# Two FFN stacks in a software pipeline: the last two iterations written out, with only the steps whose position exists

## The chip, the core and the metric

The kernel runs on one core of a Trainium2 chip. Its engines are TensorE (PE in the profile; its weight loads are PEld), VectorE (DVE), ScalarE (ACT), GpSimd (POOL) and SyncE (SP), which here only issues DMAs. Each has its own stream of instructions, and they meet through semaphores. The metric is the device time of one execution in microseconds.

## What is computed

```python
x = x + 0.5 * ffn_stack(layernorm(x))      # phase 0
x = x + recurrent_attention(layernorm(x))  # tanh state recurrence over 1024 steps
x = x + 0.5 * ffn_stack(layernorm(x))      # phase 1, same weights
# ffn_stack, DEPTH = 6, on x of (2, 1024, 128):
for i in range(DEPTH):
    x = attn_layer(shift_tokens(x), Wqkv[i], q_scale[i], k_scale[i], Wo[i]) + x
    x = ffn_layer(shift_tokens(x), ln_g[i], ln_b[i], W1[i], b1[i], W2[i], b2[i]) + x
```

`attn_layer` projects to q, k and v (16 heads of 64), normalises q and k, rotates them, attends within a window of 32 and the window ahead of it, and projects back. `ffn_layer` is a layernorm, a gated GELU of width 341 and a projection back. All is float32.

## The kernel before

A stack ("phase") works on positions: 128 tokens of both batch rows b = 0, 1. A layer has 8 positions (`POS`), a stack 6 layers, so `ITERS` is 48 iterations. Every engine has an order written out by hand (`PE_ORDER`, `ACT_ORDER`, `DVE_ORDER`, `POOL_ORDER`, `SP_ORDER`, lines 41 to 60), whose entries are (step, b, ahead): in iteration n the step works on position n + ahead. With ahead 2 run xcopy, the projections q, k, v, their squares, the rotation products (`rot`), the sums (`sum`), the norm chain (`chain`), `rtab`, `vout` and `save`. With ahead 1 run the adds and norm products of POOL (`add`, `nrm`), the transposes (`turn`, with `tout` to take them out), `score`, `max`, `exp`, `prob`, `pturn`, `pout`, `pv`, and `oout` for b = 0. With ahead 0 run `oout` for b = 1 and the chain from the output projection to the end of the layer: `wo`, `res`, `cent`, `csq`, `var`, `eps`, `pow`, `diag`, `bc`, `xn`, `xb`, then three cuts of `up`, `gelu`, `g`, then `down` and `xres`. `DEEP` is 2.

`prologue(order)` writes out what must run before iteration 0. Then each engine loops over all 48 iterations. PE, ACT and DVE loop over pairs of layers (`l2`), with a written-out body for the even layer (half 0) and one for the odd (half 1), each in a loop of 8; POOL and SP loop over layers and positions. Iteration 46 so does the ahead-2 steps for a position 48, and iteration 47 the ahead-1 steps for position 48 and the ahead-2 steps for position 49. Neither position exists, and nothing uses what those steps make. After the loops `phase_over` waits for every step's last signal, and then `xres` is copied out, transposed back (L758) and added into `x_in` (L1201). Phase 1 is written out again after the recurrence.

In the trace these steps are: `wo` L619, `cent` L624, `var` L631, `bc` L636, `up` L645, `down` L654, `turn` L552, projections L541, `score` L565 and L572, `pturn` L584, `pv` L602 (PE); `res` and `xres` L1021, `eps` L1031, `xn` L1036, `g` L1042, `max` L1001 and L1002, `prob` L1008 to L1010, `rot` L976 (DVE); `exp` L810, `xb` L841, `gelu` L846 (ACT); `add` L431, `nrm` L439, `pow` L444 (POOL).

## Time and profile before

| | |
|---|---|
| median of 3 runs | 5230.49 us (5227.07 to 5232.9) |
| the profiled execution, its own time | 5231.83 us |
| its span | 5229.9 us |
| busy share of the span | PE 82%, DVE 90%, ACT 70%, POOL 47% |
| phase 0 | to about 1766 us |
| recurrence | about 1766 to 3472 us |
| phase 1 | to the end |

A time in the rows is the microsecond from the start of the span. A square bracket gives the idle time of the engine ahead of the instruction and what ended it; "issue" is idle time for which the profile shows no wait. PEclk is the granted clock of TensorE as a share of 2.4 GHz, so 0.50 is 1.2 GHz.

### The profile page before, as it was taken

How to read it: one execution, taken by the hardware profiler on the slowest of the kernel's cores; microseconds unless marked ns; L12 is line 12 of the kernel's file. 1: busy time of each engine (PE TensorE's matmuls, PEld its weight loads, DVE VectorE, ACT ScalarE, POOL GpSimd, SP SyncE). 2: the span in 40 equal slices, each digit the busy share in tenths (PEclk: the TensorE clock that was granted, in tenths of full speed). 3: DMA queues.
4: the chain of work that ended last, by engine and by line, in shares of the span. 5: the costliest groups of instructions: out<-in, count | busy, mean ns of one | idle time of the engine just before them, and what ended most of it. 6: DMA issues, size and time to landing. Idle time of an engine off the chain costs nothing.

```text
span 5229.9 us, 199479 instructions
## 1 busy us (share of the span) xinstructions
PE 4267.3 (82%) x63995; PEld 2892.6 (55%) x63995; DVE 4701.0 (90%) x18196; ACT 3681.0 (70%) x8186; POOL 2480.1 (47%) x3033
## 2 busy tenths in 40 slices
PE   6999999999999735555555555559999999999998
PEld 4666667666766413333333333336666666666666
DVE  6989889898989579999999999968989898989898
ACT  4666666666666548888888888846766666666666
POOL 4656555555555113333333333325556555555554
PEclk8999999999999855555555555569999999999999
DMA  4333433334333121111111111114333433343433
GB/s 126 91 106 89 109 101 88 105 96 116 87 105 96 47 56 46 46 46 46 46 43 44 45 46 46 46 34 113 96 104 86 118 96 105 87 115 96 109 89 88
DMA packets 236535, 425.15 MB, mean 81 GB/s; under 512 B 66554, under 2 KB 89936, under 8 KB 234644
## 3 DMA queue, kind: packets, MB, share of 16 engines
q1 hardware_dynamic: 236436, 423.68, 30.0%
q8 instruction: 80, 1.31, 0.1%
q14 instruction: 19, 0.16, 0.0%
HBM read 313.20 MB, written 110.36 MB: 81 GB/s over the span
## 4 chain that ended last, share of the span: by engine, by line
DVE 27%; PE 26%; issue 6%; ACT 2%; DVEq 2%; POOL 1%; POOLq 0%; ACTq 0%
DVE arena L1119 16%; PE rings L541 8%; DVE arena L1126 6%; PE rings L552 3%; PE psM L619 3%; PE psX L572 3%; PE psX L602 2%; DVE arena L1010 2%; PE psM L645 2%; PE psM L654 1%; DVE arena L976 1%; DVE arena L1008 1%; PE rings L584 1%; DVEq L1118 1%; PE psX L565 1%
## 5 line engine op out<-in xcount | busy, mean ns | idle before, releaser
L892 ACT ACTIVATE arena<-arena 128x32 f32<-128x32 f32 x4096 | 1318.7, 322 | 262.2 <-DVE arena L1126 241.9
L431 POOL TENSOR_TENSOR arena<-arena 128x512 f32<-128x512 f32 x784 | 976.0, 1274 | 891.9 <-DVE arena L976 891.9
L976 DVE TENSOR_TENSOR arena<-rings,rope_tab 128x512 f32<-128x512 f32 x1600 | 992.7, 682 | 206.7 <-ACT arena L786 205.1
L541 PE MATMUL rings<-wqkv,arena 128*128 (+1 forms) x2400 | 1168.7, 610 | 10.4 <-ACT xres L765 7.2
L439 POOL TENSOR_TENSOR arena<-arena 128x1024 f32<-128x1024 f32 x392 | 738.2, 1904 | 592.6 <-DVE arena L949 592.3
L765 ACT ACTIVATE arena<-rings 128x512 f32<-128x512 f32 x815 | 447.4, 599 | 565.9 <-PE rings L552 463.2
L493 POOL TENSOR_TENSOR arena<-arena 128x128 f32<-128x128 f32 x1024 | 441.3, 431 | 646.7 <-ACT arena L892 636.8
L786 ACT ACTIVATE arena<-rings 128x512 f32<-128x512 f32 x800 | 478.0, 597 | 262.4 <-PE rings L541 250.3
L702 PE MATMUL rings<-arena 4*128 (+1 forms) x516 | 313.2, 708 | 393.4 <-DMA arena<-kq_dram 382.9
L541 PEld LDWEIGHTS rings<-wqkv,arena 128*128 128x128 f32 x2400 | 415.0, 191 | 333.7 <-issue 303.8
L702 PE MATMUL psM<-arena 4*128 (+1 forms) x516 | 312.4, 707 | 301.9 <-DVE arena L1126 301.9
L1119 DVE SCALAR_TENSOR_TENSOR arena<-arena,rings 128x33 f32<-128x33 f32 x2049 | 486.5, 237 | 16.4 <-DVEq L1139 0.7
L1126 DVE SCALAR_TENSOR_TENSOR arena<-rings,arena 128x32 f32<-128x32 f32 x2048 | 500.5, 244 | 0.0
L1126 DVE SCALAR_TENSOR_TENSOR arena<-psM,arena 128x32 f32<-128x32 f32 x2048 | 499.0, 244 | 0.0
L984 DVE TENSOR_REDUCE arena<-arena 128x16 f32<-128x1024 f32 x400 | 474.9, 1205 | 14.2 <-ACT arena L786 14.2
L1119 DVE SCALAR_TENSOR_TENSOR arena<-arena,psM 128x33 f32<-128x33 f32 x2048 | 482.0, 235 | 0.0
L602 PEld LDWEIGHTS psX<-arena 64*64 64x64 f32 x25088 | 391.7, 135 | 121.8 <-issue 121.7
L602 PE MATMUL psX<-arena 64*64 64x32 f32 x25088 | 408.8, 220 | 44.9 <-issue 18.5
L552 PE MATMUL rings<-ident,arena 128*128 128x128 f32 x3136 | 416.0, 276 | 22.2 <-POOL arena L439 18.0
L552 PEld LDWEIGHTS rings<-ident,arena 128*128 128x128 f32 x3136 | 362.2, 142 | 66.8 <-POOL arena L439 19.6
L619 PE MATMUL psM<-arena,wo 128*128 128x256 f32 x1536 | 359.5, 388 | 17.1 <-issue 11.7
L702 PEld LDWEIGHTS rings<-arena 4*128 4x128 f32 x516 | 128.1, 307 | 409.0 <-issue 371.1
(130 smaller groups left out, 7516.3 us busy)
## 6 DMA issues: line engine op xcount, KB each, us to landing
arena<-v_dram SPq DMA_DIRECT2D x784, 256.0 KB, 4.8
v_dram<-v_al SPq DMA_DIRECT2D x200, 512.0 KB, 2.9
arena<-kq_dram SPq DMA_DIRECT2D x516, 128.0 KB, 2.5
wqkv<-in_ffn_Wqkv SPq DMA_DIRECT2D x13, 1536.0 KB
wo<-in_ffn_Wo SPq DMA_DIRECT2D x52, 128.0 KB
w<-in_ffn_W SPq DMA_DIRECT2D x13, 341.0 KB
kq_dram<-arena SPq DMA_DIRECT2D x64, 64.0 KB, 2.0
arena<-kq_dram SPq DMA_DIRECT2D x129, 16.0 KB
```

Of the source, the lines that this page charges most:

```text
L431: ins = pool.tensor_tensor(dst[:, :, a:a + h], dst[:, :, a:a + h], src[:, :, h - a:DH - a], ALU.add)
L439: pool.tensor_tensor(z, z, rn[:, at:at + HEADS].unsqueeze(2).broadcast_to([P, HEADS, DH]), ALU.mult).then_inc(done[f"nrm_{'qk'[t]}", b], 1)
L541: pe.matmul(bank if name != "v" else bank.rearrange("p (k d) -> p k d", d=DH), xs[:, b, :], w, start=True, stop=True).then_inc(done[name, ...
L552: ins = pe.transpose(bank[:, j * P:(j + 1) * P], turned[:, b, at:at + P], ident[:, :])
L602: ins = pe.matmul(psX[odd * DH:(odd + 1) * DH, at:at + WIN], v_win[e * DH:(e + 1) * DH, b, w, k * DH:(k + 1) * DH], pT[e * DH:(e + 1) * DH ...
L619: ins = pe.matmul(y_ps, wo[:, half, c, :], oT[:, c, :, :], start=(c == 0), stop=(c == PAIRS - 1))
L702: pe.matmul(key_banks[k][:, :, 0:RN], spread[:, :], kq_in[:, bass.ds(it % 2, 1), k * PAIR * STEP:(k + 1) * PAIR * STEP], start=True, stop= ...
L786: act.activation(squares[:, b, at:at + BANK], bank_of(name, b, ph, i, n, c)[:, :], ACT.Square).then_inc(done[f"sq_{name}", b], 1)
L892: act.activation(hist[:, s, g, 0:RN], arg[:, g, :], ACT.Tanh, scale=betas[:, s // BLOCK, 0, s % BLOCK, g:g + 1]).then_inc(state, 1)
L976: ins = dv.tensor_tensor(dst[:, b, at:at + BANK].rearrange("p (h d) -> p h d", d=DH), src, tab, ALU.mult)
L1119: dv.scalar_tensor_tensor(out=spent[:, g, :], in0=hist[:, (s - 1) % UNROLL, g, :], scalar=betas[:, s // BLOCK, 1, s % BLOCK, g:g + 1], in1 ...
L1126: dv.scalar_tensor_tensor(out=arg[:, g, :], in0=key(s, g, RN), scalar=nd[:, g:g + 1], in1=hist[:, (s - 1) % UNROLL, g, 0:RN], op0=ALU.mult ...
```

## The change

`epilogue(order, iters)` lists, for the last two iterations, the entries whose position exists: iteration 46 keeps ahead 0 and 1, iteration 47 keeps ahead 0 only. All loops end two iterations earlier. For PE, ACT and DVE the pair loop now runs twice (layers 0 to 3); layer 4 stands behind it as a loop of 8 of its own, layer 5 as a loop of 6, and then the epilogue in straight line with constant positions. POOL has one loop of 46 in place of two nested ones. SP runs five layers in the loop, then the last one with 6 passes; it no longer loads layer 0's weights again in the last layer of phase 1. The waits that counted on the steps that are gone (semaphore counts, the bank of a step that no longer exists, `xres` waiting for `xcopy` of the next position) are taken along.

```diff
+def epilogue(order, iters):
+
+    return [(name, b, n + ahead, n) for n in range(iters - DEEP, iters) for name, b, ahead in order if n + ahead < iters]
...
         def count(name, b, ph, i, k=None):
 
             per = PER.get(name, 1)
-            return i * per + ((ITERS + AHEAD[name, b]) * ph * per + (per if k is None else k) + BEGIN)
+            return i * per + (ITERS * ph * per + (per if k is None else k) + BEGIN)
...
+                    if passes == POS or ph + 1 < phases:
+                        load_layer((l + 1) % layers, (l + 1) % 2)
+                    with sp.Fori(0, passes) as p:
                         for name, b, ahead in SP_ORDER:
                             steps[name](ph, l * POS + p + ahead, b)
+
+                with sp.Fori(0, layers - 1) as l:
+                    layer(l, POS)
+                layer(layers - 1, POS - DEEP)
+                for name, b, i, _ in epilogue(SP_ORDER, ITERS):
+                    steps[name](ph, i, b)
...
-                with pe.Fori(0, layers // 2) as l2:
+                def layer(l2, half, passes):
+                    with pe.Fori(0, passes) as p:
+                        n = l2 * (2 * POS) + p + half * POS
+                        ring_now[0] = len(RING_FIRST)
+                        for name, b, ahead in PE_ORDER:
+                            steps[name](ph, n + ahead, b, n, half)
+
+                with pe.Fori(0, layers // 2 - 1) as l2:
                     for half in range(2):
-                        with pe.Fori(0, POS) as p:
-                            n = l2 * (2 * POS) + p + half * POS
-                            ring_now[0] = len(RING_FIRST)
-                            for name, b, ahead in PE_ORDER:
-                                steps[name](ph, n + ahead, b, n, half)
+                        layer(l2, half, POS)
+                layer(layers // 2 - 1, 0, POS)
+                layer(layers // 2 - 1, 1, POS - DEEP)
+                for name, b, i, n in epilogue(PE_ORDER, ITERS):
+                    if name in EMPTIES:
+                        ring_now[0] = len(RING_FIRST) + RING_STEPS.index((name, b))
+                    steps[name](ph, i, b, n, 1)
...
             def down(ph, i, _, half, n):
                 await_(dv, "down", 0, ph, i)
-                await_(dv, "xcopy", 0, ph, i + 1)
+                if not (isinstance(i, int) and i + 1 == ITERS):
+                    await_(dv, "xcopy", 0, ph, i + 1)
                 residual(xres, xmid, psM[1], i).then_inc(done["xres", 0], 1)
```

ACT and DVE are split in the same way as PE.

How it moves instructions, at three places. First PE, from the second half of the loop's last body to the transposes back. Before, projections (L541) and attention of positions that do not exist stand in the loop up to its end:

```order
L584 MATMUL rings<-ident,arena 128x128 x8
L645 MATMUL psM<-arena,w 85x256 x2
L602 MATMUL psX<-arena 64x32 x64
L654 MATMUL psM<-gT,w 128x256 x3
L748 REGISTER_ALU
L748 COMPARE_AND_BRANCH
L746 REGISTER_ALU
L746 COMPARE_AND_BRANCH
L758 MATMUL rings<-ident,arena 128x128 x16
```

In the changed kernel the written-out iteration 47 on PE is the following (L639 is `wo`, L644 `cent`, L651 `var`, L656 `bc`, L665 `up`, L674 `down`, L787 the transposes back):

```order
L622 MATMUL psX<-arena 64x32 x64
L674 MATMUL psM<-gT,w 128x256 x3
L639 MATMUL psM<-arena,wo 128x256 x8
L644 MATMUL psM<-xmid,center 128x256
L651 MATMUL psM<-mean_col,arena 128x1 x2
L656 MATMUL psM<-arena,ones 128x256
L665 MATMUL psM<-arena,w 128x256 x4
L665 MATMUL psM<-arena,w 85x256 x2
L674 MATMUL psM<-gT,w 128x256 x3
L787 MATMUL rings<-ident,arena 128x128 x16
```

No projection, transpose, score or `pv` is left in it.

Second DVE, at the same place. Before, the end of the last body, with the norm chain's last step, `rot` (L976) and then `xres` (L1021):

```order
L948 TENSOR_TENSOR nt<-nt 128x64
L938 REGISTER_ALU
L949 SCALAR_TENSOR_TENSOR arena<-nt 128x64
L976 TENSOR_TENSOR arena<-rings,rope_tab 128x512 x4
L1021 TENSOR_TENSOR xres<-psM,xmid 64x2x128 x2
L1192 REGISTER_ALU
L1192 COMPARE_AND_BRANCH
L1190 REGISTER_ALU
L1190 COMPARE_AND_BRANCH
L1201 SCALAR_TENSOR_TENSOR x_in<-rings,x_in 128x512 x4
```

After, all of DVE's iteration 47 (L1057 `res` and `xres`, L1067 `eps`, L1072 `xn`, L1078 `g`):

```order
L1057 TENSOR_TENSOR xmid<-psM,xres 64x2x128 x2
L1067 TENSOR_SCALAR arena<-psM 128x2
L1072 TENSOR_TENSOR arena<-psM,arena 128x256
L1078 SCALAR_TENSOR_TENSOR gT<-psM,cols,arena 128x256 x2
L1078 SCALAR_TENSOR_TENSOR gT<-psM,cols,arena 85x256
L1057 TENSOR_TENSOR xres<-psM,xmid 64x2x128 x2
L1247 SCALAR_TENSOR_TENSOR x_in<-rings,x_in 128x512 x4
```

Only the tail of the position's own chain is left on DVE.

Third ACT, around the first `exp` of a body. Before, in the even layers' body, it follows the copies without a table load (that body has its load at its head, row L765 ACT_TABLE_LOAD):

```order
L765 ACTIVATE kT<-kT 128x8x32
L765 ACTIVATE kT<-rings 128x4x128 x2
L765 ACTIVATE arena<-rings 128x512 x2
L810 ACTIVATE arena<-arena 128x1024
L841 ACTIVATE arena<-arena,cols 128x256
```

After, in the body of layer 4, which is an even layer too:

```order
L794 ACTIVATE kT<-kT 128x8x32
L794 ACTIVATE kT<-rings 128x4x128 x2
L794 ACTIVATE arena<-rings 128x512 x2
L839 ACT_TABLE_LOAD
L839 ACTIVATE arena<-arena 128x1024
```

In that body the load moved from the head to the place ahead of `exp`, where the odd layers' body has had it before.

## Rows read from the trace of the kernel before

**Rows 1.** The page: its first line, span and instructions.

```profile
span 5229.9 us, 199479 instructions
```

**Rows 2.** Timeline, DVE, phase 0 end: start us, length us, engine, line, op.

```profile
1689.74 0.86 DVE L1021 TENSOR_TENSOR xmid<-psM,xres 64x256 f32 x2
...
1723.82 0.86 DVE L1021 TENSOR_TENSOR xmid<-psM,xres 64x256 f32 x2
...
1756.08 0.85 DVE L1021 TENSOR_TENSOR xres<-psM,xmid 64x256 f32 x2
```

**Rows 3.** Timeline, PE, in the last loop iteration of phase 0.

```profile
1719.61 3.62 PE L619 MATMUL psM<-arena,wo 128*128 128x256 f32 x16
...
1725.65 0.59 PE L624 MATMUL psM<-xmid,center 128*128 x2
...
1732.71 1.04 PE L552 MATMUL rings<-ident,arena 128*128 128x128 f32 x8
...
1739.06 1.03 PE L645 MATMUL psM<-arena,w 128*128 128x256 f32 x4
...
1749.56 2.07 PE L602 MATMUL psX<-arena 64*64 64x32 f32 x128 [0.17 <-issue]
...
1751.56 1.56 PE L654 MATMUL psM<-gT,w 128*128 128x256 f32 x6
```

**Rows 4.** Timeline, the other engines, in the same iteration.

```profile
1728.71 0.71 POOL L444 TENSOR_TENSOR arena<-arena,root_exp 128x2 f32<-128x2 f32 x1
...
1729.37 1.91 POOL L439 TENSOR_TENSOR arena<-arena 128x1024 f32<-128x1024 f32 x1
...
1734.43 0.41 DVE L1036 TENSOR_TENSOR arena<-psM,arena 128x256 f32<-128x256 f32 x1
...
1734.51 1.28 ACT L810 ACT_TABLE_LOAD   x1
...
1740.83 1.23 DVE L1002 TENSOR_TENSOR arena<-psX,arena 128x1024 f32<-128x1024 f32 x1
...
1743.31 1.06 ACT L810 ACTIVATE arena<-arena 128x1024 f32<-128x1024 f32 x1
...
1745.68 0.47 ACT L846 ACTIVATE arena<-psM,cols 128x256 f32<-128x256 f32 x1
```

**Rows 5.** Timeline, DVE: `res` of iterations around the loops' changes of layer.

```profile
371.29 0.86 DVE L1021 TENSOR_TENSOR xmid<-psM,xres 64x256 f32 x2
...
408.12 0.86 DVE L1021 TENSOR_TENSOR xmid<-psM,xres 64x256 f32 x2
...
1168.22 0.86 DVE L1021 TENSOR_TENSOR xmid<-psM,xres 64x256 f32 x2
...
1207.97 0.86 DVE L1021 TENSOR_TENSOR xmid<-psM,xres 64x256 f32 x2 [5.71 <-PE psM L619]
...
1246.15 0.86 DVE L1021 TENSOR_TENSOR xmid<-psM,xres 64x256 f32 x2
...
3828.86 0.86 DVE L1021 TENSOR_TENSOR xmid<-psM,xres 64x256 f32 x2
...
3867.71 0.86 DVE L1021 TENSOR_TENSOR xmid<-psM,xres 64x256 f32 x2
...
4627.71 0.86 DVE L1021 TENSOR_TENSOR xmid<-psM,xres 64x256 f32 x2
...
4666.36 0.86 DVE L1021 TENSOR_TENSOR xmid<-psM,xres 64x256 f32 x2 [4.63 <-PE psM L619]
...
4702.60 0.86 DVE L1021 TENSOR_TENSOR xmid<-psM,xres 64x256 f32 x2
...
4736.47 0.86 DVE L1021 TENSOR_TENSOR xmid<-psM,xres 64x256 f32 x2
```

**Rows 6.** Timeline, PE: output projection of phase 0's first iteration.

```profile
88.81 6.37 PE L619 MATMUL psM<-arena,wo 128*128 128x256 f32 x16 [1.21 <-ACT arena L765]
```

**Rows 7.** Windows: us, PE, PEld, DVE, ACT, POOL busy, PEclk, DMA, GB/s.

```profile
88.00:90.00 2.00, 1.19 (x3) 1.04 (x4) 0.00 (x0) 0.97 (x2) 2.00 (x2) 0.50 0.70 164
```

More of the change, by code:

```diff
@@ L279, in phase_over @@
         def phase_over(eng, ph, with_fin=True):
-            for (name, b), ahead in AHEAD.items():
-                await_(eng, name, b, ph, ITERS - 1 + ahead)
+            for name, b in AHEAD:
+                await_(eng, name, b, ph, ITERS - 1)
             if with_fin:
@@ L398, in _, with layer @@
                     steps[name](ph, i, b)
-                with sp.Fori(0, layers) as l:
+                def layer(l, passes):
                     await_(sp, "down", 0, ph, l * POS - 1)
                     sp.wait_ge(in_w, loads_of(ph, l))
-                    load_layer((l + 1) % layers, (l + 1) % 2)
-                    with sp.Fori(0, POS) as p:
+                    if passes == POS or ph + 1 < phases:
+                        load_layer((l + 1) % layers, (l + 1) % 2)
+                    with sp.Fori(0, passes) as p:
                         for name, b, ahead in SP_ORDER:
                             steps[name](ph, l * POS + p + ahead, b)
+                with sp.Fori(0, layers - 1) as l:
[3 more added lines that the diff above has]
+                    steps[name](ph, i, b)
             sp.wait_ge(fin, 2 * phases - 1)
@@ L504, in _ @@
                     steps[name](ph, i, b)
-                with pool.Fori(0, layers) as l:
-                    with pool.Fori(0, POS) as p:
-                        for name, b, ahead in POOL_ORDER:
-                            steps[name](ph, l * POS + p + ahead, b)
+                with pool.Fori(0, ITERS - DEEP) as n:
+                    for name, b, ahead in POOL_ORDER:
+                        steps[name](ph, n + ahead, b)
+                for name, b, i, _ in epilogue(POOL_ORDER, ITERS):
+                    steps[name](ph, i, b)
         @block.tensor
@@ L524, in bank_for @@
                     at = k - len(RING_FIRST)
-                    name, b = RING_STEPS[at - 2]
-                    i = n + (AHEAD[name, b] - (1 if at < 2 else 0))
+                    back = 2
+                    while True:
+                        name, b = RING_STEPS[(at - back) % len(RING_STEPS)]
+                        i = n + (AHEAD[name, b] - (back - at + len(RING_STEPS) - 1) // len(RING_STEPS))
+                        if not isinstance(i, int) or i < ITERS:
+                            break
+                        back += 2
                     for e in EMPTIES[name]:
@@ L800, in tout @@
                     copy(kT[:, b, :, 0:WIN], kT[:, b, :, P:P + WIN]).then_inc(tail_copied[b], 1)
[L801 removed]
+                    act.wait_ge(tail_copied[b], i + (ITERS * ph + 1))
                 for c in range(2):
@@ L918, in _, with layer @@
                     steps[name](ph, i, b, 0, None)
-                with act.Fori(0, layers // 2) as l2:
-                    for half in range(2):
-                        with act.Fori(0, POS) as p:
-                            n = l2 * (2 * POS) + p + half * POS
-                            for name, b, ahead in ACT_ORDER:
-                                steps[name](ph, n + ahead, b, half, n)
+                def layer(l2, half, passes):
+                    with act.Fori(0, passes) as p:
+                        n = l2 * (2 * POS) + p + half * POS
+                        for name, b, ahead in ACT_ORDER:
+                            steps[name](ph, n + ahead, b, half, n)
+                with act.Fori(0, layers // 2 - 1) as l2:
+                    for half in range(2):
+                        layer(l2, half, POS)
+                layer(layers // 2 - 1, 0, POS)
+                layer(layers // 2 - 1, 1, POS - DEEP)
+                for name, b, i, n in epilogue(ACT_ORDER, ITERS):
+                    steps[name](ph, i, b, 1, n)
                 phase_over(act, ph, with_fin=False)
@@ L1189, in _, with layer @@
                     base += LINKS.get(name, 0)
-                with dv.Fori(0, layers // 2) as l2:
-                    for half in range(2):
-                        with dv.Fori(0, POS) as p:
-                            n = l2 * (2 * POS) + p + half * POS
-                            for name, b, ahead in DVE_ORDER:
-                                run(name, b, ph, n + ahead, half, n, n * links_n + (base + links_at[name, b]))
-                chain[0], chain[1] = base + ITERS * links_n, 0
+                def layer(l2, half, passes):
+                    with dv.Fori(0, passes) as p:
+                        n = l2 * (2 * POS) + p + half * POS
+                        for name, b, ahead in DVE_ORDER:
+                            run(name, b, ph, n + ahead, half, n, n * links_n + (base + links_at[name, b]))
+                with dv.Fori(0, layers // 2 - 1) as l2:
+                    for half in range(2):
+                        layer(l2, half, POS)
+                layer(layers // 2 - 1, 0, POS)
+                layer(layers // 2 - 1, 1, POS - DEEP)
+                base += (ITERS - DEEP) * links_n
+                for name, b, i, n in epilogue(DVE_ORDER, ITERS):
+                    run(name, b, ph, i, 1, n, base)
+                    base += LINKS.get(name, 0)
+                chain[0], chain[1] = base, 0
                 phase_over(dv, ph, with_fin=False)
```

1 line of the change is left out of this document (removed).

## The prediction, made before the changed kernel had run

> **What bounds the kernel now.** I read the shares of the page first, then DVE's timeline over both stacks, then the last iteration of a stack on all engines. The span is 5229.9 us [rows 1]; the profiled execution took 5231.83 us, the median of the runs is 5230.49. Each stack runs 48 iterations of almost equal length, and `res` of DVE is a good clock for them: from iteration 46 to 47 it takes 1723.82 - 1689.74 = 34.08 us [rows 2]. In the last iteration all engines still do the full round, half of it for positions that do not exist. PE has done its last matmul at 1751.56 + 1.56 = 1753.12 [rows 3], yet `xres`, for which the rest of the program waits, starts at 1756.08 and ends at 1756.93 [rows 2], because DVE first finishes the norm chain and `rot` of position 49. From `wo` at 1719.61 [rows 3] to that end are 37.3 us. So with the work for absent positions gone, the tail becomes a chain of waits from engine to engine, and this chain has to be worked out.
>
> **Iteration 46, which keeps ahead 0 and 1.** Its critical path is the attention of position 47. I use the same steps one iteration later in the trace, counted from `wo` at 1719.61. POOL ends the last `nrm` at 1729.37 + 1.91 = 1731.28 [rows 4]; nothing that feeds it is removed. The transpose for it starts at 1732.71 [rows 3], 1.4 us late, because PE had other work ahead of it; part of that is projections, and I take 0.8 us back. The table load and the first `exp` then follow as now (1734.51 [rows 4]). `max` of b = 1 ends at 1740.83 + 1.23 = 1742.06, and its `exp` starts at 1743.31 [rows 4], 1.25 us late, because ACT first squares the k of a position two ahead. That is 1.2 us back, and some 0.6 us more comes from the sums and `rot` that no longer stand between DVE's steps. Together 2.6 us. From there to the next `wo` the path is latency (`prob`, `pturn`, `pout`, `pv` of 2.07 us [rows 3], `oout`) and stays. DVE is relieved of about half its work, but that is not worth half an iteration: POOL's `nrm` and the chain behind it set the pace. So 34.08 becomes 31.5 us.
>
> **Iteration 47, which keeps ahead 0.** This is the pure chain. `wo` 3.62, `res` 0.86, `cent` 0.59, `csq` with its copy about 0.75, `var` and `bc` each like `cent` 0.6, `eps` 0.15, `pow` 0.71, `diag` about 0.7, `xn` 0.41, `xb` 0.5, `up` 1.03, `gelu` 0.47, `g` about 0.47, the third `up` again 1.03, `gelu` and `g` 0.85, `down` 1.56, `xres` 0.85 [rows 2 to 4]; where I write "about" the step is a pair of short instructions of the size of those in [rows 4]. The sum is 15.7 us. There are 18 hand-overs between engines; `xres` to PE and back in this trace shows 0.05 to 0.3 us each, I take 0.15, so 2.7 us. That makes 18.4 us in place of 37.3: 18.9 us less. No table load stands in it, since `gelu` of iteration 46 left the right table. Both iterations: 21.5 us per stack, if TensorE keeps its clock and the code is there when it is wanted.
>
> **TensorE's clock.** It will not keep it, I think. In the first iteration of phase 0 `wo` took 6.37 us in place of 3.62 [rows 3, 6], at a granted clock of 0.50 [rows 7], after a stretch in which PE had worked with gaps, waiting for ACT and for its own code. The new iteration 47 is of that kind: after `wo` PE has three short steps in 9 us. At 1.2 GHz the steps behind `wo` cost 5.4 us more (`cent`, `var` and `bc` 0.6 each, two `up` 1.0 each, `down` 1.6), `wo` 2.75 more, and the end of iteration 46 (`pturn`, `pv` 2.07) about 2. The bounds are 0 and 10.2 us; I take 5.0 us, the part behind `wo`, since `wo` itself follows `pv` and `down`, which keep PE busy.
>
> **Code that is run for the first time.** Entering a body that stands next in line costs PE time. From iteration 7 to 8 to 9, an even layer into an odd one for the first time: `res` to `res` is 408.12 - 371.29 = 36.83 in phase 0 and 3867.71 - 3828.86 = 38.85 in phase 1 [rows 5], 2.75 and 4.77 over the plain 34.08. The epilogue is such an entry, with projections left out, and PE has slack in it while it waits. So 0 to 4.8 us; I take 2.0.
>
> **The jump back that goes.** The pair loop jumped back to its head at iterations 16 and 32. At 32 that cost, in phase 0, (1207.97 - 1168.22) - 34.08 = 5.67 and (1246.15 - 1207.97) - 33.87 = 4.31, together 10.0; in phase 1 4666.36 - 4627.71 and 4702.60 - 4666.36 give 4.57 + 2.37 = 6.9 [rows 5]. The idle time ahead of these `res` is a wait for `wo`. Now layer 4 stands in line behind layer 3, and I price it as the entry above: 2.75 and 4.77. So 7.2 and 2.2 us are saved, 9.4 in all, between 0 and 9.4. The entry into layer 5 was in line before and stays.
>
> The Trainium skill, "Runtime: NRT & Kernel Launch", section "Instruction fetch mechanics", says that code is prefetched strictly in sequence, that a crossing into the next block is mostly hidden, and that a taken branch out of the window stalls the engine. The second half agrees with the rows, the first does not: entries in line cost 2.75 and 4.77 us. By its rule the epilogue and layer 4 would cost nothing, and the sum below would come to 5184 instead of 5195.
>
> **The table load of layer 4.** Even layers ran at 4736.47 - 4702.60 = 33.87 us [rows 5], odd ones at 34.08 [rows 2]. The difference is where ACT loads the table for `exp`: at the head of the even body, behind other waits, but right ahead of `exp` in the odd one (1.28 us, [rows 4]), where DVE waits for it. The new body of layer 4 has it ahead of `exp`. 8 iterations by 0.21 are 1.7 us per stack, 3.4 in all. If the difference had another cause, this is 0.
>
> **Edits at nothing.** POOL's loop of 46 in place of two nested ones and SP's split loops: POOL is idle half of the time, SP only issues. The dropped weight load of layer 0 in phase 1 (it started near iteration 40) had no one waiting for it; if it disturbed transfers, a few tenths are gained. `phase_over` waits for the same signals, the last of them is `xres` as before. The recurrence between the stacks is not touched.
>
> **The sum.** 2 x (-21.5 + 5.0 + 2.0) = -29.0; the jump -9.4; the table load +3.4. Together -35.0 us, from 5231.8 to 5196.8 on the profiled execution, and from the median of 5230.5 to 5195.5 us.
>
> **Rivals.** (a) TensorE keeps 2.4 GHz in both iterations, for instance since matmuls follow each other closely enough. Then the 5.0 go: -45, 5185.5 us. For it: in the last iteration before, `wo` took the short 3.62 us [rows 3] right behind the end of the attention. Against it: [rows 6, 7]. (b) The epilogue runs cold from end to end: 10.2 us for the clock and 4.8 for the code in each stack, and the jump saves half. 2 x (-21.5 + 15.0) - 4.7 + 3.4 = -14.3, 5216 us. For it: the prologue, which is straight code with the same gaps, shows both. Against it: iteration 46 has little idle PE time. (c) The tail was hidden: something that the chain does not show, such as a late semaphore of `save` or `win`, ends each stack at nearly the old time. Then only small terms are left, 5228 us. Against it: DVE is busy without a gap up to `xres`, and nobody but ACT, which waits for it, starts behind. (d) Slower: the new bodies lie in PE's instruction memory so that one block has to be fetched anew in every pass. Layers 4 and 5 make 14 passes per stack, 28 in all. The time decides at 35 / 28 = 1.25 us a pass, and a stall of the size of an entry, 2.75 us, makes 77 us: 5195.5 + 77 = 5272. Against it: the same bodies ran in steady iterations without such stalls in both halves and both stacks; only their addresses change.
>
> **Chances.** The forecast, with its mix of half clock and partly hidden code, 0.55; (a) 0.15; (b) 0.20; (c) 0.05; (d) 0.05. The measurement can tell about 0.2%, 10 us, from no change. The forecast, (a) and nearly all of (b) are faster than 5220: 0.88. A tail of (b) with (c) is within 0.2%: 0.07. (d) is slower: 0.05. For the range, the low end takes the forecast with neither clock nor code cost, -29.0 - 14.0 - 9.4 + 3.4 = -49, and a little for waits that I priced too high: 5178. The high end takes in the middle of (b): 5218.
>
> **What would show it.** In the changed profile: `res` of iteration 46 to `res` of iteration 47 near 31.5 us and the `wo` of 47 to the end of `xres` near 23 us, with `up` and `down` at twice their length and PEclk at 0.50 there; `exp` of b = 1 directly behind `max`; `res` to `res` into iteration 32 near 37 to 39 us once, with no second slow iteration behind it; layer 4 at 34.05 and not 33.87. The prediction is wrong if iteration 46 stays at 34 us, if `wo` of iteration 47 takes 6.4 us in both stacks, or if plain passes of layers 4 and 5 are longer than 34.1 us.

## The result: 55 us saved where 35 were forecast

| | us |
|---|---|
| before, median of 4 runs | 5228.83 (5227.07 to 5232.9) |
| changed, median of 4 runs | 5173.63 (5171.25 to 5178.59) |
| ratio | 0.989, 95% interval 0.9878 to 0.9902 |
| forecast | 5195.5, range 5178 to 5218 |

The change saves 55 us where 35 were forecast, and the time lies 4 us below the range. The direction was right, the size was not. The profiled execution took 5171.25 us, 60.6 less than the one before; it was the fastest of its four, so the parts below add up to 5 us more than the medians give.

From the page of the changed kernel: span, busy shares, and the queue that fetches TensorE's code.

```profile
span 5169.4 us, 195748 instructions
...
PE 4199.9 (81%) x62771; PEld 2848.6 (55%) x62771; DVE 4616.7 (89%) x18044; ACT 3628.5 (70%) x8096; POOL 2437.1 (47%) x3001
...
q8 instruction: 87, 1.43, 0.1%
```

The span is 60.5 us shorter. `q8` moves code in packets of 16384 bytes (1.43 MB over 87). It is TensorE's: with 64 instructions more on TensorE (an experiment below) it has 88 packets, with more on ScalarE alone still 87. Before there were 80: more code is fetched and yet the kernel is faster.

DVE's `res` of the changed kernel (L1057 now), the counterpart of [rows 2, 5]: the start of iterations 32 and 33, then 46 and 47 of phase 0, then 8 and 9, 32 and 33, 46 and 47 of phase 1.

```profile
1199.13 0.86 DVE L1057 TENSOR_TENSOR xmid<-psM,xres 64x256 f32 x2
...
1236.53 0.86 DVE L1057 TENSOR_TENSOR xmid<-psM,xres 64x256 f32 x2
...
1683.41 0.86 DVE L1057 TENSOR_TENSOR xmid<-psM,xres 64x256 f32<-64x256 f32 x2
...
1714.90 0.86 DVE L1057 TENSOR_TENSOR xmid<-psM,xres 64x256 f32<-64x256 f32 x2 [2.62 <-PE psM L639]
...
3798.31 0.86 DVE L1057 TENSOR_TENSOR xmid<-psM,xres 64x256 f32 x2
...
3832.36 0.86 DVE L1057 TENSOR_TENSOR xmid<-psM,xres 64x256 f32 x2
...
4620.43 0.86 DVE L1057 TENSOR_TENSOR xmid<-psM,xres 64x256 f32 x2
...
4659.46 0.86 DVE L1057 TENSOR_TENSOR xmid<-psM,xres 64x256 f32 x2 [4.61 <-PE psM L639]
...
5107.89 0.86 DVE L1057 TENSOR_TENSOR xmid<-psM,xres 64x256 f32<-64x256 f32 x2
...
5139.32 0.86 DVE L1057 TENSOR_TENSOR xmid<-psM,xres 64x256 f32<-64x256 f32 x2 [2.64 <-PE psM L639]
```

Iteration 46 takes 31.49 and 31.43 us, where 31.5 stood in the forecast (before any stall). Into iteration 33 one slow step of 37.40 and 39.03 us is left, where there were two. And iteration 8 to 9 of phase 1 takes 34.05 us, where it took 38.85: an entry into a loop body that the change was not meant to touch has become free.

The last iteration of phase 0 on PE (L639 `wo`, L644 `cent`, L656 `bc`, L665 `up`, L674 `down`), the counterpart of [rows 3]:

```profile
1711.21 3.64 PE L639 MATMUL psM<-arena,wo 128*128 128x256 f32 x16
...
1715.81 0.70 PE L644 MATMUL psM<-xmid,center 128*128 128x256 f32 x2 [0.95 <-DVE xmid L1057]
...
1719.70 1.22 PE L656 MATMUL psM<-arena,ones 128*128 128x256 f32 x2 [1.75 <-ACT arena L794]
...
1721.98 4.76 PE L665 MATMUL psM<-arena,w 128*128 128x256 f32 x12 [1.06 <-ACT arena L870]
...
1727.90 1.54 PE L674 MATMUL psM<-gT,w 128*128 128x256 f32 x6 [1.17 <-DVE gT L1078]
```

The same stretch on the other engines (POOL L457 `pow`, ACT L870 `xb` and L875 `gelu`, DVE L1057 `xres`), as [rows 4]:

```profile
1718.23 0.69 POOL L457 TENSOR_TENSOR arena<-arena,root_exp 128x2 f32<-128x2 f32 x1 [27.39 <-DVE arena L1067]
...
1721.42 0.51 ACT L870 ACTIVATE arena<-arena,cols 128x256 f32<-128x256 f32 x1 [1.77 <-DVE arena L1072]
...
1724.09 0.47 ACT L875 ACTIVATE arena<-psM,cols 128x256 f32<-128x256 f32 x1 [2.17 <-PE psM L665]
...
1729.47 0.86 DVE L1057 TENSOR_TENSOR xres<-psM,xmid 64x256 f32<-64x256 f32 x2 [1.72 <-PE psM L674]
```

From `wo` at 1711.21 to the end of `xres` at 1730.33 are 19.1 us, in place of 37.3. Every engine waits here for the one before it in the chain, as the brackets show. `wo` still takes 3.64 us and `down` 1.54, both at full speed; of the long steps only `bc` (1.22) and the three `up` (4.76 for what took 3.1) are stretched. The windows over them (columns as in [rows 7]) show when:

```profile
1716.00:1718.00 2.00, 1.12 (x6) 0.63 (x5) 0.01 (x1) 0.75 (x2) 0.00 (x0) 1.00 0.00 0
1718.00:1720.00 2.00, 0.30 (x1) 0.30 (x2) 0.15 (x1) 0.69 (x2) 0.69 (x1) 0.76 0.00 0
1720.00:1722.00 2.00, 0.94 (x3) 0.22 (x2) 0.42 (x1) 0.51 (x1) 0.00 (x0) 0.50 0.00 0
1722.00:1724.00 2.00, 2.00 (x5) 1.64 (x6) 0.00 (x0) 0.00 (x0) 0.00 (x0) 0.50 0.00 0
1724.00:1726.00 2.00, 2.00 (x7) 1.42 (x6) 0.48 (x1) 0.68 (x2) 0.00 (x0) 0.54 0.00 0
1726.00:1728.00 2.00, 0.83 (x5) 0.36 (x4) 0.96 (x2) 0.74 (x2) 0.00 (x0) 1.00 0.00 0
```

The granted clock was 0.50, which is 1.2 GHz, from about 1719 to 1726, after PE had worked only in short steps with waits in between; then it rose again, in time for `down`.

Where the 60.5 us of the two spans went, by the starts of `res`:

| part | phase 0 | phase 1 | sum | forecast |
|---|---|---|---|---|
| tail, `res` 47 to end of `xres` | 33.11 to 15.43 | 33.08 to 15.02 | -35.7 | |
| iteration 46 | 34.08 to 31.49 | 34.08 to 31.43 | -5.2 | -29.0 with the tail |
| iterations 32 to 34 (jump back gone) | -6.5 | -1.4 | -7.9 | -9.4 |
| layer 4, plain passes at 34.05 | +1.3 | +1.4 | +2.7 | +3.4 |
| all other entries and first iterations | -1.3 | -10.5 | -11.8 | 0 |
| the rest (recurrence, prologue) | | | -2.6 | 0 |

Two lines carry the miss: the tail and iteration 46 together gave 12 us more than forecast, and another 12 came from entries that the forecast took as fixed. The last line means nothing: from the end of `xres` in phase 0 to the first `res` of phase 1 the traces of all these kernels show 1792 to 1805 us, though only three of the edits touch that stretch.

### The profile page after: what moved, and what is told of

Its sections match the earlier page's. It is cut to its first block, busy times and chain, and to the rows that moved or that the text cites. A ratio compares the mean times of both kernels' runs of the same rounds, so it can differ in the third digit from the quotient of the medians.

```text
span 5169.4 us, 195748 instructions
## 1 busy us (share of the span) xinstructions
PE 4199.9 (81%) x62771; PEld 2848.6 (55%) x62771; DVE 4616.7 (89%) x18044; ACT 3628.5 (70%) x8096; POOL 2437.1 (47%) x3001
## 3 DMA queue, kind: packets, MB, share of 16 engines
q8 instruction: 87, 1.43, 0.1%
## 4 chain that ended last, share of the span: by engine, by line
DVE 28%; PE 25%; issue 7%; DVEq 2%; ACT 1%; POOL 0%; ACTq 0%; POOLq 0%
DVE arena L1156 17%; PE rings L561 7%; DVE arena L1163 5%; PE rings L572 3%; PE psM L639 3%; PE psX L592 2%; DVE arena L1046 2%; PE psX L622 2%; DVE arena L1012 2%; PE psM L665 2%; PE psM L674 1%; DVE arena L1044 1%; DVEq L1155 1%; PE rings L604 1%; PE psX L585 1%
## 5 line engine op out<-in xcount | busy, mean ns | idle before, releaser
L444 POOL TENSOR_TENSOR arena<-arena 128x512 f32<-128x512 f32 x768 | 956.2, 1275 | 864.5 <-DVE arena L1012 864.5
L561 PE MATMUL rings<-wqkv,arena 128*128 (+1 forms) x2304 | 1120.3, 609 | 9.9 <-ACT xres L794 7.8
L1012 DVE TENSOR_TENSOR arena<-rings,rope_tab 128x512 f32<-128x512 f32 x1536 | 953.7, 683 | 182.6 <-ACT arena L815 179.7
L452 POOL TENSOR_TENSOR arena<-arena 128x1024 f32<-128x1024 f32 x384 | 722.9, 1903 | 572.9 <-DVE arena L985 572.7
L794 ACT ACTIVATE arena<-rings 128x512 f32<-128x512 f32 x799 | 438.6, 599 | 561.2 <-PE rings L572 444.0
L815 ACT ACTIVATE arena<-rings 128x512 f32<-128x512 f32 x768 | 458.8, 597 | 250.1 <-PE rings L561 237.4
L561 PEld LDWEIGHTS rings<-wqkv,arena 128*128 128x128 f32 x2304 | 398.9, 191 | 320.1 <-issue 284.9
L1156 DVE SCALAR_TENSOR_TENSOR arena<-arena,psM 128x33 f32<-128x33 f32 x2048 | 492.7, 241 | 0.0
L1020 DVE TENSOR_REDUCE arena<-arena 128x16 f32<-128x1024 f32 x384 | 456.1, 1206 | 8.2 <-ACT arena L815 8.2
L622 PEld LDWEIGHTS psX<-arena 64*64 64x64 f32 x24576 | 385.3, 136 | 117.1 <-issue 117.1
L622 PE MATMUL psX<-arena 64*64 64x32 f32 x24576 | 401.7, 220 | 41.9 <-issue 14.5
L572 PE MATMUL rings<-ident,arena 128*128 128x128 f32 x3072 | 405.1, 275 | 19.1 <-POOL arena L452 18.0
L572 PEld LDWEIGHTS rings<-ident,arena 128*128 128x128 f32 x3072 | 352.8, 141 | 60.6 <-POOL arena L452 20.1
L639 PE MATMUL psM<-arena,wo 128*128 128x256 f32 x1536 | 357.7, 387 | 10.2 <-issue 5.8
```

Source lines behind the costliest of these rows:

```text
L444: ins = pool.tensor_tensor(dst[:, :, a:a + h], dst[:, :, a:a + h], src[:, :, h - a:DH - a], ALU.add)
L452: pool.tensor_tensor(z, z, rn[:, at:at + HEADS].unsqueeze(2).broadcast_to([P, HEADS, DH]), ALU.mult).then_inc(done[f"nrm_{'qk'[t]}", b], 1)
L561: pe.matmul(bank if name != "v" else bank.rearrange("p (k d) -> p k d", d=DH), xs[:, b, :], w, start=True, stop=True).then_inc(done[name, ...
L572: ins = pe.transpose(bank[:, j * P:(j + 1) * P], turned[:, b, at:at + P], ident[:, :])
L622: ins = pe.matmul(psX[odd * DH:(odd + 1) * DH, at:at + WIN], v_win[e * DH:(e + 1) * DH, b, w, k * DH:(k + 1) * DH], pT[e * DH:(e + 1) * DH ...
L639: ins = pe.matmul(y_ps, wo[:, half, c, :], oT[:, c, :, :], start=(c == 0), stop=(c == PAIRS - 1))
```

## Experiments

In all of them plain iterations ran at 33.86 and 34.05 us as before, unless said otherwise. By "phase sum" I mean `res` of iteration 0 to `res` of iteration 47. Each run is compared with its own runs of the kernel before (5226.9 to 5229.0 us). Phase sums and tails are those of the one profiled execution of each kernel.

### Only the split of the loops

```diff
-                with pe.Fori(0, layers // 2) as l2:
+                with pe.Fori(0, layers // 2 - 1) as l2:
                     for half in range(2):
...
+                layer(layers // 2 - 1, 0)
+                layer(layers // 2 - 1, 1)
```

The same on ACT and DVE; nothing is dropped.

> The kernel before with one part of the change alone: on TensorE, ScalarE and VectorE the pair loop runs twice and layers 4 and 5 have loops of 8 of their own; no step is dropped and nothing is written out. My theory (the gain is the dropped work, the split is small): the jump back at iteration 32 goes, -8 us, layer 4 gets its table load ahead of exp, +3 us, so 5224 us, give or take 5 for where the code lies. Rival (the extra gain of about 20 us over the forecast is the new placing of the code in phase 1): 5205 to 5212 us, with res-to-res into iterations 9 and 25 of phase 1 back at 34.1 us in place of 38.9 and 39.2.

Measured: 5223.72 us, ratio 0.9994 (0.9985 to 1.0004). The 5224 us expected of the split held, and the split alone is worth nothing that can be told from zero. But its parts are not nothing: into iteration 25 of phase 1 the slow step fell from 39.16 to 35.80 us, and into 17 it rose from 36.74 to 40.15. So entries move by 3 us either way when code moves.

### Written out, all steps kept

```diff
-    return [(name, b, n + ahead, n) for n in range(iters - DEEP, iters) for name, b, ahead in order if n + ahead < iters]
+    return [(name, b, n + ahead, n) for n in range(iters - DEEP, iters) for name, b, ahead in order]
```

The counts and waits are set back to match, and SP loads layer 0's weights again in the last layer of phase 1.

> The changed kernel with its loops and its written-out epilogue, but the epilogue keeps all steps, those of positions 48 and 49 too. Theory: iteration 46 to 47 is 34.1 us or more again, the tail from wo to the end of xres 37 us plus what straight code costs on first sight; total 5222 to 5232 us. Rival (straight code is itself faster, because positions are constants): well below the split kernel, 5210 us or less.

Measured: 5216.82 us, ratio 0.9976 (0.9966 to 0.9986). The total is below the range given, the step is as expected: iteration 46 to 47 takes 36.79 and 37.58 us, the tail 35.5 and 33.7. PE's timeline of that iteration shows what the straight code costs on first sight, idle time in the middle of `score` for which there is no wait:

```profile
1694.02 0.34 PE L591 MATMUL psX<-kT,arena 64*32 64x64 f32 x14 [1.21 <-issue]
...
1701.07 0.66 PE L591 MATMUL psX<-kT,arena 64*32 64x64 f32 x40 [1.19 <-issue]
```

So a full iteration of straight code costs 2.7 to 3.5 us over the 34.08 of the loop. The changed kernel's gain is then the dropped work: from this kernel to it 43 us on the medians, and 50 us in iteration 46 and the tail of the profiled pair, less what other entries gave back.

### Trimmed in iteration 47 only

```diff
-    return [(name, b, n + ahead, n) for n in range(iters - DEEP, iters) for name, b, ahead in order if n + ahead < iters]
+    return [(name, b, n + ahead, n) for n in range(iters - DEEP, iters) for name, b, ahead in order
+            if n < iters - 1 or ahead == 0]
```

Counts, waits and the weight load follow, as in the run before.

> The changed kernel, but iteration 46 keeps all its steps, those of position 48 too; only iteration 47 is trimmed to ahead 0. Theory: res to res from 46 to 47 is 34 us (2.6 us more than with both trimmed, in each phase), the tail from wo to the end of xres stays at 19.1 us: 5174 + 5 = 5179 us. Rival (the work of iteration 46 delays the tail too, since position 48's norm chain and rot stand on DVE ahead of xres): 5185 us or more.

Measured: 5201.60 us, ratio 0.9956 (0.994 to 0.9973), 23 us more than I expected. What the run was made for came out: 46 to 47 takes 33.13 and 33.16 us, 1.7 more than in the changed kernel, and the tail is 16.4 and 15.8 us. So nearly all of the gain of the tail comes from trimming iteration 47. What trimming 46 gives is less certain, 1.7 us per phase and 0.8 in the tail: these two lengths move as much with the place of the code, as the next experiment shows. The other 20 us or so are elsewhere: phase 1's sum is 1641.05 us against 1612.31, with single steps of 44.13 us into iteration 16 and 44.72 into 41. Neither theory had that. It made the place of the code the main suspect.

### The changed kernel, its code shifted on TensorE

```diff
             begin(pe, PE_ORDER)
+            for _ in range(K):
+                pe.sem_inc(apart, 1)
```

K stands for 64, 128 and 256; nothing waits for the increments.

> The changed kernel with 128 semaphore increments more on TensorE ahead of everything, where it waits for the first loads; they shift all of its code by 128 instructions. Theory (what an entry into a new loop body costs depends on where its code lies): plain iterations stay at 33.86 and 34.05 us, but the slow ones change: some entries of phase 1 that cost 0 now (iterations 9 and 25) cost 3 to 5 us, others lose as much; total within 5165 to 5190 us and not 5174. Rival (the entries cost what they cost for reasons of time, such as the waits of the other engines): the same slow iterations with the same lengths, 5174 us.

> The changed kernel with 64 semaphore increments more at TensorE's start: its code lies a quarter of a fetched block further. Theory (place in the block decides): a third pattern of slow entries, neither that of the changed kernel nor that of 128; total anywhere from 5165 to 5205 us, with the tail from res of iteration 47 to the end of xres still 15 to 16.5 us and iteration 46 still 31.4 us. Rival (only a shift by a half block or more hurts): the pattern of the changed kernel, 5174 us.

> The changed kernel with 256 semaphore increments more at TensorE's start, so that all of its code lies one fetched block (16384 bytes, 256 instructions) further. Theory (the cost of an entry into a new loop body depends on where in a block the body's fast stretches of 256 matmul instructions lie): the same slow iterations as the changed kernel, within 1 us each, no stall into iterations 9 and 25 of phase 1; total 5170 to 5180 us. Rival (any shift upsets the fetches, or the size of the code does): slow entries as with 128, 5195 us or more.

| K | time, ratio (interval) | phase sums 0, 1 | phase 1: into 9, 25 | tails |
|---|---|---|---|---|
| 0 | 5173.63, 0.989 (0.9878 to 0.9902) | 1619.3, 1612.3 | 34.05, 34.09 | 15.4, 15.0 |
| 64 | 5188.28, 0.9924 (0.9908 to 0.9941) | 1610.4, 1639.8 | 41.78, 40.39 | 16.5, 15.2 |
| 128 | 5203.89, 0.9952 (0.9935 to 0.9969) | 1626.3, 1630.8 | 39.21, 39.99 | 16.2, 16.5 |
| 256 | 5201.81, 0.995 (0.9933 to 0.9966) | 1621.6, 1608.4 | plain | 15.7, 15.3 |

A shift of 64 or 128 instructions changes nothing that the kernel computes and moves its time by 15 and 30 us. With 128 the time is 14 us above the range that I gave. A shift of 256 brings the old pattern back: phase sums within 4 us, no stall into 9 and 25. Single slow steps still differ by up to 2.2 us, where I had expected 1. Iteration 46 takes 30.0 to 31.8 us in these three kernels, and did not stay at 31.4 as I had expected for K = 64. Nor is the time of one kernel as fixed as its code: with K = 128 one of four executions took 5190.6 us and the others 5202 to 5206. The total for 256 was out by 25 us for a trivial reason that I had not reckoned with, the increments themselves outlast PE's first wait. In this kernel `res` of iteration 0 starts at

```profile
120.88 0.86 DVE L1059 TENSOR_TENSOR xmid<-psM,xres 64x256 f32 x2 [7.68 <-PE psM L639]
```

in place of 95.56; less these 25.3 us the median is 5176.5. So the place within a stretch of 256 instructions decides which entries are slow. The Trainium skill, "Runtime: NRT & Kernel Launch", section "Instruction fetch mechanics", gives the same stretch, blocks of 16 KiB with 256 instructions. That a crossing is mostly hidden, as it says, the runs do not bear out for bursts of small matmuls.

PE's timeline of iteration 8 of phase 1 shows what happens there. In the kernel before, two stalls stand within the `score` matmuls (L572):

```profile
3838.50 0.31 PE L572 MATMUL psX<-kT,arena 64*32 64x64 f32 x2 [2.08 <-issue]
...
3846.87 0.45 PE L572 MATMUL psX<-kT,arena 64*32 64x64 f32 x29 [0.86 <-issue]
```

In the changed kernel the same matmuls (L592) run through, 128 in 1.49 us each time:

```profile
3804.39 1.49 PE L592 MATMUL psX<-kT,arena 64*32 64x64 f32 x128
...
3810.29 1.49 PE L592 MATMUL psX<-kT,arena 64*32 64x64 f32 x128
```

With K = 128 they stall in `score` and in `pv` (L622):

```profile
3832.21 0.30 PE L592 MATMUL psX<-kT,arena 64*32 64x64 f32 x2 [1.46 <-issue]
...
3842.47 0.66 PE L622 MATMUL psX<-arena 64*64 64x32 f32 x29 [1.93 <-issue]
```

That these stalls stand at the boundaries of blocks can be counted. From one stall to the next in iteration 46 of phase 0 of the changed kernel PE runs

```profile
1690.83 0.31 PE L592 MATMUL psX<-kT,arena 64*32 64x64 f32 x5 [1.49 <-issue]
1691.07 1.09 PE L572 MATMUL rings<-ident,arena 128*128 128x128 f32 x8
1692.00 0.60 PE L656 MATMUL psM<-arena,ones 128*128 128x256 f32 x2
1692.43 1.04 PE L572 MATMUL rings<-ident,arena 128*128 128x128 f32 x8
1694.31 0.59 PE L585 MATMUL psX<-masks_h,ident_h 128*128 128x512 bf16 x2 [0.84 <-DVE arena L1038]
1694.83 1.21 PE L592 MATMUL psX<-kT,arena 64*32 64x64 f32 x101
...
1697.64 0.44 PE L592 MATMUL psX<-kT,arena 64*32 64x64 f32 x27 [1.60 <-issue]
```

which are 5 + 8 + 2 + 8 + 2 + 101 = 126 matmuls, each with its weight load: 252 instructions, and a few that the timeline does not show. Between the two stalls of the kernel before there are 125 matmuls, between those of K = 128 also 125, and in ten more pairs of neighbouring stalls of over 0.6 us inside a pass, from seven kernels, 125 to 127. In one further pair there are 253, which is two blocks.

The small matmuls of `score` and `pv` come 256 instructions in 1.5 to 2.1 us (128 matmuls and their weight loads). For the fetch of a packet there is only an estimate: `q8`'s 87 packets took 0.1% of 16 engines' span, a rounded share, so 0.5 to 1.4 us each. Where a boundary falls so that the next packet is wanted in the middle of such a burst, PE mostly stops for 1 to 2 us, now and then for 3 or 4; where it falls into the slower steps, the fetch is hidden. That is the reading; the fetch of a single packet was not timed against a single stall.

A stall has a second cost. Behind the one at 3838.50 in the kernel before, the next transposes take 1.97 us in place of 1.04,

```profile
3838.74 1.97 PE L552 MATMUL rings<-ident,arena 128*128 128x128 f32 x8
...
3840.00:3842.00 2.00, 2.00 (x10) 1.71 (x9) 1.80 (x4) 1.14 (x2) 2.00 (x2) 0.50 0.10 24
```

and the window (columns as in [rows 7]) has a granted clock of 0.50. The clock was at 1.00 up to the stall, and also through the whole of this iteration in the changed kernel. The longest steps have both in bulk: with K = 64 the one of 44.65 us into iteration 16 of phase 1 holds a single idle time of 9.31 us where the pair loop jumps back, ahead of a `wo` that then takes 5.07 us in place of 3.62:

```profile
4077.68 5.07 PE L639 MATMUL psM<-arena,wo 128*128 128x256 f32 x16 [9.31 <-issue]
```

In the changed kernel as it is, the same idle time is 2.89 us. The DMA engines moved 276 GB/s during those 9 us, the next layer's weights, against 80 on average; whether a fetch of code is slower behind them was not tested.

### The kernel before, shifted

The same edit in the kernel before, K = 64 and 128.

> The kernel before with 64 semaphore increments more at TensorE's start, nothing else. Theory (the cost of entries depends on the place of the code, and the kernel before is as exposed to it as the changed one): plain iterations and the tail as before (33.1 us from res to the end of xres), the excess of the slow entries moves by 5 us or more in at least one phase; total 5215 to 5250 us. Rival (the kernel before is not sensitive, only the changed one with its many bodies): 5228 us within 3.

> The kernel before with 128 semaphore increments more at TensorE's start. Theory: a third total in 5215 to 5255 us, plain iterations and tail unchanged. Rival: 5228 us within 3.

Measured: K = 64 5200.46 us, ratio 0.9949 (0.9933 to 0.9966), phase sums 1616.8 and 1616.2; K = 128 5246.69 us, ratio 1.0044 (1.0028 to 1.0061), phase sums 1626.2 and 1645.5. The first is 15 us below the range that I gave. The tails are 33.1 us in all four phases. With K = 128 `res` of iterations 8 and 9 of phase 1 stand at

```profile
3822.03 0.86 DVE L1023 TENSOR_TENSOR xmid<-psM,xres 64x256 f32 x2
...
3863.67 0.86 DVE L1023 TENSOR_TENSOR xmid<-psM,xres 64x256 f32 x2 [4.38 <-PE psM L619]
```

which are 41.64 us. So the kernel before ranges from 5200 to 5247 us with nothing changed but the place of its code, and 28 us, half of what the change gave, could have been had by 64 increments. The comparison of the two kernels as they are holds a share of luck: at K = 64 the change is worth 12 us, at K = 128 43, at K = 0 55. The part that does not hang on luck can be read from the two places where work was dropped. In every placing the tail went from 33.1 to between 15.0 and 16.5 us and iteration 46 from 34.1 to between 30.0 and 31.8: 19 to 22 us per phase, 38 to 44 in all. The rest, of either sign, is the place of the code.

### Placing each phase

The changed kernel with K = 64 at the start, and 96 increments at each of two places in the recurrence where PE waits some 30 us, so that phase 0 lies as with K = 64 and phase 1 as with 256.

> The changed kernel with 64 increments more at TensorE's start and 192 more in two idle stretches of TensorE within the recurrence: phase 0 lies where it did with 64, phase 1 a whole block of 256 further than in the changed kernel. Theory (place within a block decides, phase by phase): phase 0 from res of iteration 0 to res of 47 takes 1610 us as with 64 (1619 in the changed kernel), phase 1 takes 1608 to 1612 us as in the changed kernel (1640 with 64), total 5165 us. Rival (the slow phase 1 with 64 came from phase 0's place or from the run): phase 1 near 1640, total 5190 us.

Measured: 5159.61 us, ratio 0.9871 (0.9855 to 0.9888). Phase 0 takes 1609.5 us, phase 1 1610.5, as foretold from the shifted runs, and iteration 46 takes 30.0 us in both phases. The total is 5 us under the 5165 that I expected. The place is a cause that can be steered, phase by phase.

### The table load

```diff
                         for name, b, ahead in ACT_ORDER:
                             steps[name](ph, n + ahead, b, half, n)
+                        act.activation(hint[:, :], mean_col[:, :], ACT.Exp)
```

> The changed kernel with one tiny exp (128x1, into a tile that nobody reads) on ScalarE at the end of every pass of the four loop bodies, so that the table for exp is loaded there and not ahead of the first exp of the next pass. Theory (the 0.19 us between even and odd layers is that load): layers 1, 3, 4 and 5 run at 33.86 us in place of 34.05; 30 iterations per phase by 0.19 are 11 us, total 5163 us; TensorE's code is untouched, so the slow entries stay. Rival (the difference has another cause, such as the register work for the odd half): 34.05 stays or grows by the tiny instruction, 5174 to 5180 us.

Measured: 5161.79 us, ratio 0.9872 (0.9856 to 0.9889), 12 us under the changed kernel. ACT's timeline in a pass of layer 4:

```profile
1293.95 1.28 ACT L954 ACT_TABLE_LOAD   x1
...
1295.25 0.20 ACT L954 ACTIVATE hint<-mean_col 128x1 f32<-128x1 f32 x1
...
1311.83 1.06 ACT L840 ACTIVATE arena<-arena 128x1024 f32<-128x1024 f32 x1
```

The load now follows the last `gelu` of a pass, with the tiny `exp` of 0.20 us behind it, and the real `exp` of the next pass (L840) has none ahead of it. The plain passes of all layers run at 33.85 us. So the 0.2 us between even and odd layers were that load, as the forecast had it. They give 6 us per phase, and the total of 5163 that I expected was near. But the slow entries did not stay: TensorE's code is the same, yet slow steps moved by up to 3 us (into 17 of phase 1 from 35.79 to 38.81, into 41 from 38.99 to 36.30), and iteration 46 takes 33.7 us in phase 0, with three stalls of 1.4 to 2.2 us and the clock at 0.50 in parts, but 28.6 in phase 1. So the place of TensorE's code alone does not fix how long each stall is.

### The clock in the tail

```diff
+                    for _ in range(62):
+                        pe.sem_inc(apart, 1)
...
+                fill = {("wo", 0): 8, ("cent", 0): 7, ("var", 0): 14, ("bc", 0): 8, ("up", 1): 4, ("up", 2): 8, ("down", 0): 48}
...
+                    if n == ITERS - 1:
+                        for j in range(fill.get((name, b), 0)):
+                            pe.transpose(ring[3][:, j % 4 * P:(j % 4 + 1) * P], ident[:, :], ident[:, :])
```

The 62 increments stand ahead of phase 1 alone and, with the 97 transposes of phase 0 and their weight loads, make a whole block of 256.

> The changed kernel with 97 transposes of the identity more per phase on TensorE, into a bank that is free, in the gaps of iteration 47 and between down and the transposes back, and 62 semaphore increments ahead of phase 1 so that its later code keeps its place in the blocks. Theory (the clock fell to 1.2 GHz in iteration 47 and costs some 2 us there): the granted clock stays at 1.00, the up matmuls go back to 1.03 us each, the tail from res to the end of xres falls from 15.4 to about 13.5 us and the transposes back from 3.65 to about 2 us: 3.3 us per phase, total 5167 us. Rival (the extra matmuls stand ahead of the chain's and delay it as much): 5174 us or more.

Measured: 5170.62 us, ratio 0.9892 (0.9875 to 0.9908), so 3 us under the changed kernel, within the spread of the runs. PE's end of phase 1 (L665 `up`, L674 `down`, L787 the added transposes, L793 the transposes back):

```profile
5145.65 1.99 PE L665 MATMUL psM<-arena,w 128*128 128x256 f32 x8 [0.18 <-ACT arena L876]
...
5150.19 1.53 PE L674 MATMUL psM<-gT,w 128*128 128x256 f32 x6 [0.29 <-DVE gT L1084]
...
5151.57 5.40 PE L787 MATMUL rings<-ident 128*128 128x128 f32 x48
...
5159.53 3.47 PE L793 MATMUL rings<-ident,arena 128*128 128x128 f32 x16 [2.56 <-issue]
```

Two `up` take 1.99 us, each at full speed, and the tail is 13.54 us in both phases, against 15.43 and 15.02. So the low clock cost 1.9 us in phase 0 and 1.5 in phase 1, not 5.0. The tails of up to 16.5 us in the shifted kernels fit this: in phase 0 of all three the three `up` take 5.49 us, in place of 4.76, so up to 3.0 us was paid there. The second half of the expectation failed: the transposes back are no faster and no earlier (3.47 us at 5159.53, as 3.65 at 5159.51). The 48 transposes end at 5156.97, and then PE spends 2.56 us on "issue", most likely on the waits of `phase_over`, which it otherwise works off while idle.

### All together

> All together: the tiny exp at the end of each pass, transposes of the identity in the gaps of the tail (76 behind down, so that they last until the transposes back), and the placing of the run before (64 at the start, 198 in the recurrence, since the extra transposes of phase 0 are 250 instructions). If the effects add: 5162 of the tiny exp, -9 for phase 0's place, -3.8 for the clock in the tail, -3 for the transposes back at full clock: 5146 us. If the tiny exp and the place interact, 5155 us.

Measured: 5144.10 us, ratio 0.9845 (0.9828 to 0.9861): phase sums 1598.8 and 1602.5, tails 13.5 us. It is the fastest version, 29.5 us under the changed kernel. The total is as summed, but partly by luck, since the parts are not. The phases gave 30 us where 21 were summed, 6 of the 30 in iteration 46, which takes 28.6 us in both. The transposes back, which were to give 3 us, lost some: in phase 1 they start 9.8 us behind the end of `xres` (5129.89, 5120.12), in place of 5.2 in the changed kernel. The 76 transposes behind `down` end only at 5127.52, after `xres` is copied out at 5125.16. What the clock gave in the tails, 3.4 us, is lost again behind them. Fewer transposes would be better; that was not tried.

## Why the prediction was wrong, step by step

The mechanism of the change was right; three terms of the sum failed. The clock was put at 5.0 us per stack and cost 1.9 and 1.5 us in the tail. The first-sight code was put at 2.0 us on top of an iteration 46 that was itself priced 1.5 us too long; the two together measured 31.5 us, not 33.5. And every entry into a body other than that of layer 4 and the epilogue was put at nothing, with no more reason than that it was in line before: together they gave 11.8 us, in the main by the new place of the code.

- **What bounds the end of a stack**: right. With the absent work gone, the tail is a chain of waits, and it was cut from 37.3 to 19.1 us.
- **Iteration 46**: 31.5 forecast, 31.49 and 31.43 measured, and `exp` of b = 1 starts 0.04 us behind `max`, as foretold. But the agreement is partly luck. In phase 0 PE has the two stalls in `score` shown above (1690.83, 1697.64). In phase 1 it has none, `score` runs 128 matmuls in 1.49 us both times, and there the granted clock fell to 0.50 at the end of the attention, where `pturn` and `up` take

```profile
5128.72 1.80 PE L604 MATMUL rings<-ident,arena 128*128 128x128 f32 x8 [1.77 <-DVE arena L1046]
5130.31 1.91 PE L665 MATMUL psM<-arena,w 128*85 128x256 f32 x4
```

  in place of 1.09 and 1.03 us. The placed kernel has neither in phase 0 and takes 30.0 us. So the chain itself was 1.5 us shorter than I had it, and stalls in one phase and the clock in the other took that back; chain and first-sight code together were put at 33.5.
- **Iteration 47**: 18.4 us at full clock forecast; measured 19.1 less the 1.9 of the clock, 17.2. The hand-overs took 0.03 to 0.08 us where I took 0.15 (`wo` ends at 1714.85, `res` starts at 1714.90).
- **TensorE's clock**: of the terms in the sum this was the most mis-sized. The fall came, but `cent`, `var` and `down` ran at full clock, and of 5.0 us only 1.9 and 1.5 were paid in the tail. I took the whole stretch behind `wo` as slow, because `wo` of the first iteration had been slow from end to end; in the changed kernel it is low from 1719 to 1726 and up again before `down`. Even with the 1.4 us in iteration 46 of phase 1, which I had in the bounds but not in the value, it is 1.9 and 2.9 us. The 5.0 was the middle of the bounds of 0 and 10.2, and the middle was too high.
- **The jump back**: -7.9 measured, -9.4 forecast. **The table load**: +2.7 measured, +3.4 forecast, cause shown by a run of its own.
- **The entries that "stay"**: they did not. The forecast priced the entry into layer 4 by one that cost 2.75 or 4.77 us and saw that these two prices differ between phases for the same code, but did not ask why. The answer, in the main the place of the code within a block of 256 instructions, was the largest unknown of the sum, some 12 us in this change and up to 46 between placings, and no bound stood for it. Rival (d) named the place of the code, but only as fetching in every pass, and only as a loss. No run showed that: the plain passes never changed.
- **The rivals**: (a), the clock stays up, came closest with 5185.5, but for the wrong reason: the clock did fall. (b), (c) and (d) fell. The 5228 us of (c) is not what its terms give; the jump and the table load alone, -6.0, make 5224.5.

Open is the mechanism within a block: which distance of a boundary from `score` or `pv` costs how much, why the stall at one boundary is 1 us in one kernel and 3 or more in another, and why steps over 42 us occur in phase 1 and not in phase 0. They hold longer stalls and more time at the low clock; what makes the stalls longer is not shown.

## What to carry to other kernels

Where an engine's loop body is several blocks of code long (here some 1,270 matmuls and weight loads a pass on TensorE), price every entry into a body, and before believing a gain of half a per cent, shift the code of that engine by a quarter and a half of a block and time both kernels again. Then count the gain where the work was dropped, apart from the rest. For the end of a software pipeline, add up the chain with the lengths and hand-overs of the trace; that sum held within 2 us. A clock that falls in a chain of short steps costs only the steps that run at the low level: here 1.5 to 3.0 us of the 5.4 that all steps behind `wo` would have cost.

## What the runs showed of the hardware that I had not expected

- 64 to 128 instructions that do nothing, ahead of everything on TensorE, moved a kernel of 5.2 ms from 5200 to 5247 us in one version and from 5174 to 5204 in the other; 256 of them restored the pattern of slow iterations. Neighbouring stalls within a pass lie 125 to 127 matmuls apart, each matmul with its weight load.
- Semaphore increments on TensorE cost about 0.155 us each: with 128 of them PE's first matmul starts at 24.19 us, with 256 at 44.02 (without, it waits until 18.02).
- Behind a stall of 2.08 us in a busy stretch the granted clock fell to 0.50, and 8 transposes took 1.97 us in place of 1.04.
- A tiny `exp` of 0.20 us at the end of a pass, which pulls a table load of 1.28 us to where ACT idles, saved 12 us in all. In its profiled execution, where other steps moved too, the plain passes account for 6 us per phase.
